# Which weight sums are kept in DRAM, who joins the third layer's slabs, and where the next rows' features are made, in a five-layer recommender on one core

**Profile.** The page is one execution under the profiler, slowest core; times in us unless marked ns, Lnnn a source line. Parts: engine busy times, 40 slices in busy tenths (PEclk is TensorE's granted clock), DMA queues, the critical chain, the costliest instruction groups (busy, mean ns, idle before and its releaser), DMA issues.

```text
span 2382.4 us, 27231 instructions
## 1 busy us (share of the span) xinstructions
PE 2328.9 (98%) x10208; PEld 1918.0 (81%) x10208; DVE 1675.8 (70%) x2136; ACT 1032.2 (43%) x1433; POOL 145.7 (6%) x47
## 2 busy tenths in 40 slices
PE   6999998998999999999999999999999999999999
PEld 4888876887888888888788888888888888888887
DVE  8946766899694666689869356566977745665685
ACT  4443323544554332354455433245455442335444
POOL 2200000333010000012200000000000000000000
PEclk9999999999999999999999999999999999999999
DMA  5556567455433543663423223232332323223320
GB/s 203 186 187 211 157 218 268 167 192 199 133 133 106 184 144 105 204 235 106 154 89 98 97 89 106 97 127 95 98 104 92 99 93 101 98 98 98 98 91 25
DMA packets 86693, 320.59 MB, mean 135 GB/s; under 512 B 9754, under 2 KB 9754, under 8 KB 85538
## 3 DMA queue, kind: packets, MB, share of 16 engines
q1 hardware_dynamic: 86562, 318.85, 40.6%
HBM read 282.10 MB, written 36.72 MB: 134 GB/s over the span
## 4 chain that ended last, share of the span: by engine, by line
PE 84%; DVE 9%; DMA 4%; issue 2%; POOLq 1%; SPq 0%; ACT 0%; DVEq 0%; ACTq 0%
PE bank L716 28%; PE bank L718 28%; PE bank L717 28%; DMA kept<-stage 3%; DVE t_lo L452 2%; DVE w L430 2%; DVE joined L441 2%; DVE odd L477 1%; DVE odd L489 1%; POOLq L157 1%; DMA stage<-w_slabs 0%; DVE odd L523 0%; SPq L286 0%; DVE odd L468 0%; DMA odd<-x 0%
## 5 line engine op out<-in xcount | busy, mean ns | idle before, releaser
L716 PE MATMUL bank<-t_hi,w 128*128 128x512 f32 x3392 | 1324.6, 391 | 35.4 <-DVE t_lo L452 15.7
L717 PE MATMUL bank<-t_lo,w 128*128 128x512 f32 x3392 | 1321.7, 390 | 0.0
L718 PE MATMUL bank<-t_hi,w 128*128 128x512 f32 x3392 | 1321.5, 390 | 0.0
L430 DVE TENSOR_TENSOR w<-stage,w 128x1024 fp32r<-128x1024 f32 x424 | 525.8, 1240 | 443.3 <-ACT w L335 443.3
L716 PEld LDWEIGHTS bank<-t_hi,w 128*128 128x128 f32 x3392 | 637.9, 188 | 178.3 <-DVE w L430 28.8
L718 PEld LDWEIGHTS bank<-t_hi,w 128*128 128x128 f32 x3392 | 637.9, 188 | 133.0
L717 PEld LDWEIGHTS bank<-t_lo,w 128*128 128x128 f32 x3392 | 638.1, 188 | 132.1
L349 ACT ACTIVATE t_hi<-joined 128x512 fp32r<-128x512 f32 x360 | 227.1, 632 | 827.6 <-PE bank L718 543.0
L335 ACT ACTIVATE w<-stage 128x1024 fp32r<-128x1024 f32 x424 | 443.8, 1047 | 119.8 <-DVE stage L258 86.3
L452 DVE TENSOR_TENSOR t_lo<-joined,t_hi 128x512 fp32r<-128x512 f32 x360 | 263.6, 733 | 12.3 <-ACT t_hi L349 12.2
L258 POOL TENSOR_TENSOR stage<-stage 128x1024 f32<-128x1024 f32 x42 | 145.3, 3463 | 998.0 <-DMA stage<-w_slabs 998.0
(11 more groups left out here) (43 smaller groups left out, 673.6 us busy)
## 6 DMA issues: line engine op xcount, KB each, us to landing
stage<-w_slabs SPq DMA_DIRECT2D x340, 512.0 KB, 3.8
stage<-kept SPq DMA_DIRECT2D x182, 512.0 KB, 3.2
kept<-stage SPq DMA_DIRECT2D x70, 512.0 KB, 6.1
odd<-x SPq DMA_DIRECT2D x8, 1024.0 KB, 7.5
out<-odd SPq DMA_DIRECT2D x8, 2.0 KB
cols<-columns SPq DMA_DIRECT2D x1, 28.0 KB, 1.7
bias_out<-out_bias SPq DMA_DIRECT2D x1, 0.0 KB
```

The costliest lines, as they stand in the source:

```text
L430: nc.vector.tensor_tensor(w[:, g % SLABS, 1, :], stage[:, raw_no[g][0] % RAWS, :], w[:, g % SLABS, 0, :].bitcast(F32), ALU.subtract).then_ ...
L716: nc.tensor.matmul(to, wh, hi, start=k == 0 and not on, stop=False, skip_group_check=on)
L717: nc.tensor.matmul(to, wh, lo, start=False, stop=False, skip_group_check=on)
L718: done = nc.tensor.matmul(to, wl, hi, start=False, stop=end, skip_group_check=on)
```

**Old kernel.**

- time, median of 3 runs: 2385.96 us (2385.86 to 2386.59)
- the profiled execution: 2384.24 us, span 2382.4 us
- TensorE busy: 2328.9 us (98%), 10208 matmuls, mean granted clock 0.997
- VectorE busy: 1675.8 us (70%)
- ScalarE busy: 1032.2 us (43%)
- GpSimd busy: 145.7 us (6%)
- slab join on GpSimd (L258): 42, mean 3463 ns
- slab join on VectorE (L258): 56, mean 1221 ns
- tile sum on VectorE (L441, from `odd`): 160, mean 688 ns
- loads of plain slabs, of kept slabs, saves: 340, 182, 70, each 512 KB
- median from issue to landing of these: 3.8, 3.2, 6.1 us

**Computes.**

```python
# x: 4096 x 512 float32; layers 512 -> 2048 -> 2048 -> 1024 -> 512 -> 1
xw = x @ cross_w
h = x * xw[:, None] + cross_b + x
h = relu(h @ W1.T + b1)
h = relu(h @ W2.T + b2)
h = relu(h @ W3.T + b3)
h = relu(h @ W4.T + b4)
return h @ Wo.T + bo
```

**Patch.** It has three parts. In the first and second block the sums that are saved are chosen by slab number instead of by product: the even slabs of all five products in the first block, the odd ones in the second. The joins of the third layer move from GpSimd to VectorE. The next block's features are placed anew: `sum_cross` moves from beside M5 and M2 of the third layer to beside M4 and M5, that is earlier, and the multiplications and additions move from the third layer's M6 and M7 and the fourth's R1 to the fourth layer's R1 and R0; `sum_out` of the first half moves three tiles on in R0.

```diff
--- before.py
+++ after.py
@@ -39,7 +39,7 @@
 HALVES = {"R1": 1, "R0": 0}
 
 
-SAVED = (("M2", "M1", "M7"), ("M5", "M6"))
+SAVERS = 2
 FEATURE_ORDER = ((0, 2, 1, 3), (2, 3, 0, 1))
 
 
@@ -131,10 +131,10 @@
         splits += 1
         split_no[g] = splits
         if len(raw_no[g]) == 2:
-            by = "dve" if la is L2 else "pool"
+            by = "pool" if la is L1 else "dve"
             pairs[by] += 1
             join_no[g] = (by, pairs[by])
-            if m in SAVED[b]:
+            if s % SAVERS == b:
                 first_save[key] = (b, len(first_save))
                 slot = raw_no[g][0] % RAWS
                 saves[slot] += 1
@@ -304,7 +304,7 @@
             load(0)
             load_x(0, 1)
             for g, (b, la, i, s) in enumerate(order_of_slabs):
-                if la is L1 and (i, s) == (0, 0) and 0 < b <= len(SAVED):
+                if la is L1 and (i, s) == (0, 0) and 0 < b <= SAVERS:
                     for slot in range(RAWS):
                         sp.wait_ge(kept_stored[slot], 16 * saves_by[b][slot])
                 if la is L3 and (i, s) == (0, 2) and b + 1 < blocks:
@@ -583,27 +583,31 @@
                         multiply_feature(0, 1, j)
                     for j in range(2 * k, 2 * k + 2):
                         add_feature(0, 1, j)
-                if la is L4 and m == "R0" and 1 <= k < 5:
-                    sum_out(b, 0, k - 1)
+                if la is L4 and m == "R0" and k >= 4:
+                    sum_out(b, 0, k - 4)
                 if la is L1 and b > 0 and m in ("M4", "M2"):
                     f = 2 * la.order.index(m) + k
                     sum_out(b - 1, 1, f)
                 if b + 1 < blocks:
-                    if la is L3 and m in ("M5", "M2") and k < k_in:
-                        sum_cross(b + 1, 0 if m == "M5" else 1, k)
+                    if la is L3 and m == "M4" and k >= 4:
+                        sum_cross(b + 1, 0, k - 4)
+                    if la is L3 and m == "M5" and k < k_in:
+                        sum_cross(b + 1, 1, k)
                     if la is L3 and (m, k) == ("M2", 6):
                         split_cross(b + 1, 0)
                     if la is L3 and (m, k) == ("M3", 3):
                         split_cross(b + 1, 1)
-                    if la is L3 and m == "M6" and k < k_in:
-                        multiply_feature(b + 1, 0, k)
-                    if la is L3 and m == "M7":
+                    if la is L4 and m == "R1":
                         if k < k_in:
-                            add_feature(b + 1, 0, k)
+                            multiply_feature(b + 1, 0, k)
                         else:
-                            multiply_feature(b + 1, 1, k - k_in)
-                    if la is L4 and m == "R1" and k < k_in:
-                        add_feature(b + 1, 1, k)
+                            add_feature(b + 1, 0, k - k_in)
+                    if la is L4 and m == "R0" and k < k_in:
+                        multiply_feature(b + 1, 1, k)
+                        if k > 0:
+                            add_feature(b + 1, 1, k - 1)
+                    if la is L4 and m == "R0" and k == k_in:
+                        add_feature(b + 1, 1, k - 1)
                 if b > 0 and la is L3:
                     if (m, k) == ("M3", 6):
                         split_out(b - 1, 0)
```

**Outcome.** The edit saved 1.4% of the run time.

The kernel after the change takes 2351.31 us (median, 2351.25 to 2351.83) against 2385.91 us (2385.3 to 2386.59): 34.6 us less, a ratio of 0.9855 with a 95% interval of 0.9842 to 0.9867. The two profiled executions have spans of 2382.4 and 2350.0 us, 32.4 us apart; the medians differ by 2.2 us more.

A forecast was written before the change was run, and what follows sets the result against it. The prediction took TensorE, at 4.43 matmuls per us, to set the time over most of the span. Gains of 17 + 8 + 3 = 28 us, less 2 for new small waits, gave 2360 us, range 2352 to 2373.

The forecast's parts named there:

- single file: First block's second layer: saves and the loads waiting for them go 7.02 us apart where 24 matmuls need 5.4; 17.8 us lost.
- one step as before and a short one: Second layer, every other slab saved: two slabs take less than their matmuls' 10.8 us; 17 us given back.
- GpSimd's joins stretched VectorE's operations: First block's third layer: a VectorE sum takes 2.67 us during a GpSimd join, part of the 11 us lost.
- the size of VectorE's load after the change: Third layer's M1, M6, M7: 59.5 us less about 8 for features plus 14.6 for 12 joins, some 66 of 65 us.
- new small waits: Deduction of 2 us from the summed gains of 28 us, for small waits the change might add.
- the 3 us forecast: Second block's third layer: 278 matmuls instead of 292, 3 us, nearly all returned as only six joins fall there.
- the forecast's 26 us: Whole kernel: the gains 17 + 8 + 3 = 28 us, less 2 for new small waits.
- the two deductions: Only 8 of 11 us taken in the first block's third layer, and 2 us off for new small waits.
- its three gains: 17 us in the first block's second layer, 8 in its third layer, 3 in the second block's same stretch.
- at the limit: First block's third layer: VectorE still full after the change, some 66 us of work, so 8 of 11 us taken.
- The way to a slower kernel: VectorE holds up tiles by 2 us in 20 slabs, second layer's transfers short of bandwidth: about 2395 us; slower 0.03.

**Why the prediction had the mechanisms right and its sum too small.**

**The main cause of the measured 34.6 us is that the saves of the joined slabs no longer hold up the loads behind them for longer than the matmuls need.** With only the choice of the saved sums changed, the kernel took 2366.25 us, 20.1 us less than the kernel before in the same series (2386.37 us). The second cause is that GpSimd no longer joins slabs beside a nearly full VectorE: with only these joins moved it took 2373.52 us, 12.9 us less. Moving the features alone gave 2.5 us, and 3.2 us on top of the two others. The three taken alone add up to 35.5 us. By the spans of the profiled executions the first two are 17.2 and 10.1 us; the order is the same.

**The saves stood in single file, as forecast.** The forecast read it from save after save in the second layer of the first block, 7.0 us apart where a slab's matmuls need 5.4 us. SyncE issues in order: the save of a slab, then the loads of the next, which wait until an earlier save has landed, and only behind them the next save. The kernel before with the same saves issued by ScalarE took 2369.39 us, and its second layer lost no matmul at 276 GB/s, against 79 lost at 228 GB/s. The bytes were not the limit. The saves landed there in 5.7 us instead of 6.2 us, too little to explain it: with the 0.8 us of two loads that would be an estimated 6.5 us per slab in the old order, still above 5.4. After the change a save takes even longer there (7.8 us), but two slabs share it, where the forecast had one step as before and a short one. The forecast took 17 us for this step; the trace returned 17.8 us. TensorE was idle for 14.4 of these, and the rest is matmuls at a lower clock. Behind a wait of 7 us, whose last part was for VectorE (L480, which adds up the product M7), the first matmuls of the next product, M6, show it in the timeline of TensorE before the change:

```profile
...
382.39 0.76 PE L716 MATMUL bank<-t_hi,w 128*128 128x512 f32 x1 [6.97 <-DVE even L480]
382.96 0.63 PE L717 MATMUL bank<-t_lo,w 128*128 128x512 f32 x1
383.38 0.63 PE L718 MATMUL bank<-t_hi,w 128*128 128x512 f32 x1
...
```

They start 0.42 us apart (the last two), where 443 matmuls in 100 us are 0.23 us apart. The granted clock of these stretches says the same: 1.2 GHz behind the wait, then 2.4 GHz again.

```profile
...
382.40:386.00 3.60, 3.60 (x9) 2.88 (x10) 3.60 (x7) 0.95 (x2) 0.00 (x0) 0.54 0.90 314
386.00:389.00 3.00, 3.00 (x15) 2.44 (x14) 3.00 (x5) 0.63 (x1) 0.00 (x0) 1.00 0.79 322
...
```

A save every other slab takes away the wait and so also the slow stretch.

The Trainium skill says, in "DMA: Bandwidth & Descriptors", section "Issuing engines are not separate DMA queues", that starting DMAs from several engines only saves the sequencer's time for issuing, "which is usually small relative to the DMA itself". Here the measurement decides otherwise: issuing the saves from another engine took 17.0 us off, and most of that because the issuing sequencer also carries the waits.

**GpSimd's joins stretched VectorE's operations, as forecast.** A tile sum of 0.68 us took 2.67 us while a join ran. With the third layer's joins on VectorE and sums on GpSimd that nobody waits for, the time went back from 2373.5 to 2389.6 us, and 57 more matmuls were missing in the first block's third layer. The Trainium skill's "SBUF — State Buffer", section "Who interferes with whom", says that a VectorE instruction with two inputs in SBUF contends with a GpSimd instruction that reads SBUF, over ports that only one of them holds at a time. The traces agree: 1.99 us on top of a sum beside whole-slab joins, and at most 0.86 us (1544 ns against 688) beside GpSimd operations of half that size.

**The step that failed is the size of VectorE's load after the change.** The forecast put it at 66 us of work in 65 us in the last three of the third layer's seven products (M1, M6 and M7) in the first block, and so kept 3 of 11 us as lost there and took 2 us off for new small waits. It came out at 62.2 us, and neither loss exists: no matmul is missing in that layer, nor in the second block, where 3.4 us came back for the 3 us forecast and fourteen more plain slabs, for seven kept ones, are loaded at no cost. The forecast started from the same products in the third block, where VectorE is busy 59.5 of 65 us, took off 8 us for 12 feature operations and added 14.6 us for 12 joins. It read two things wrongly in it. That stretch also holds 3.7 us of output work for the block before (L562, L564, L571), which the first block has not got; and it holds 8 feature operations (L523, L533), not 12, the other four being just behind it. The groups of that stretch show it:

```profile
...
L533 DVE SCALAR_TENSOR_TENSOR even<-odd,cols 128x512 f32<-128x512 f32 x4 | 3.0, 746 | 0.0
...
L523 DVE TENSOR_TENSOR odd<-odd 128x512 f32<-128x512 f32 x4 | 2.7, 683 | 0.0
L571 DVE TENSOR_SCALAR odd<-bank,bias_out 1x512 f32<-1x512 f32 x2 | 1.5, 732 | 0.0
L564 DVE TENSOR_TENSOR acc_lo<-out_acc,acc_hi 128x512 fp32r<-128x512 f32 x2 | 1.4, 692 | 0.1
L562 DVE CAST acc_hi<-out_acc 128x512 fp32r<-128x512 f32 x2 | 0.8, 420 | 0.0
...
```

And the after-change stretch holds 10 joins, the other two having run ahead of it:

```profile
...
L258 DVE TENSOR_TENSOR stage<-stage 128x1024 f32<-128x1024 f32 x10 | 12.2, 1217 | 0.0
...
```

Thus 59.5 - 5.7 - 3.7 + 12.2 = 62.3 us, where 62.2 was measured. That it fits to 0.1 us is luck in part, since neighbouring operations overlap a little: the groups of that stretch add up to 65.6 us where VectorE is busy for 59.5. With no loss left, the forecast's own terms would have given 17 + 11 + 3 = 31 us, and 2355 us; the measured spans differ by 32.4 us. Of the 8.6 us by which the forecast's 26 us fell short, 5 us are the two deductions for losses that did not come, 1.3 us are what its three gains lacked (17.8, 11.1 and 3.4 us were measured), and 2.2 us are the difference between medians and profiled executions: that of the kernel before is 1.7 us below its median (2384.24 against 2385.91 us), that of the changed one 0.5 us above.

**The room that is left is small.** In the changed kernel with the features at their old places (2354.47 us) VectorE was busy 59.7 of 60 us and 12 matmuls were lost, 2.7 us. So the forecast's "at the limit" is true of the joins with the features, and the features' move, worth about 3 us, is what makes the joins on VectorE free.

**The way to a slower kernel did not come.** The forecast's path to 2395 us had VectorE hold up tiles while waiting for loads in the third layer. VectorE's waits for loads ahead of its 90 joins are 1.2 us in all, against 45.2 us ahead of 56 joins before.

**What to carry to other kernels.**

An engine that issues both saves and loads in order turns a wait for a save into a wait for everything behind it: compare the spacing of its issues (7.1 us here) with the time that the consumer needs (5.4 us) before blaming bandwidth, and thin the saves or issue them from another engine. Do not take the median of all saves for that: over the whole kernel it fell from 6.1 to 3.9 us, while in the layer that was slow it rose from 6.2 to 7.8 us. Work given to GpSimd is not free for a VectorE that is nearly full, even when nobody waits for it. When one stretch is sized from another, list its groups first and take out what only that one does.

**What the runs showed of the hardware that was not expected.**

In the kernel with only the third layer's joins moved to VectorE, sums on GpSimd that nobody reads, 56 with 114.8 us of records, cost 16.1 us, more than the 12.9 us that moving the joins had gained. GpSimd seems to be stretched as well. Two of those sums stand in its timeline once with 9.93 us and soon after with 3.26 us (times on GpSimd are rough):

```profile
...
528.59 9.93 POOL L274 TENSOR_TENSOR idle<-idle 128x512 f32<-128x512 f32 x2 [8.81 <-DMA stage<-w_slabs]
538.68 3.26 POOL L274 TENSOR_TENSOR idle<-idle 128x512 f32<-128x512 f32 x2 [0.17 <-POOL idle L274]
...
```

While the first of them was held, VectorE ran one operation behind the other at their usual 0.68 and 1.22 us. Only behind a gap of 0.14 us, ahead of 536.30 us, did VectorE's operations become long:

```profile
...
535.48 0.68 DVE L462 TENSOR_TENSOR t_lo<-joined,t_hi 128x512 fp32r<-128x512 f32 x1
536.30 1.31 DVE L451 TENSOR_TENSOR joined<-even 128x512 f32<-128x512 f32 x1
537.53 2.06 DVE L440 TENSOR_TENSOR w<-stage,w 128x1024 fp32r<-128x1024 f32 x1
...
```

The kernel before shows the same: two of GpSimd's joins stand from 525.17 us on with 10.86 us, and VectorE's sums stay at 0.68 us until one takes 2.67 us at 531.12 us, again behind a gap of 0.14 us. That the gap is what lets GpSimd in was not tried.

The median time of a save from issue to landing, all 70 together, was 6.1 us before and 3.9 us after the change, at the same size; what shortened it outside the second layer of the first block was not looked at.
